# Second MoE: where VectorE makes the second half's lo, beside the third unit's silu weighting and product

**Trace summary.** How to read it: one execution, slowest core, us unless ns; L and a number is a source line. 1 busy time by engine, 2 the same in 40 slices (tenths; PEclk the granted TensorE clock), 3 DMA queues, 4 the chain that set the end, 5 groups by cost and what they waited for, 6 DMA issues and landing times.

```text
span 445.8 us, 8543 instructions
## 1 busy us (share of the span) xinstructions
PE 438.1 (98%) x2822; PEld 372.9 (84%) x2822; DVE 282.6 (63%) x538; ACT 209.7 (47%) x393; POOL 176.8 (40%) x173
## 2 busy tenths in 40 slices
PE   8999999999999999999999999999999999999997
PEld 4688888888888888778778897978888888888886
DVE  6646765555555489976986687674555555555546
ACT  5763434343354333453367667764433443443432
POOL 5226522122124135588779676540221222212210
PEclk9999999999999999999999999999999999999999
DMA  7415343345744020000002333430434334334202
GB/s 254 132 51 167 108 139 103 87 134 155 229 123 123 27 71 1 3 1 2 1 1 76 80 104 87 124 105 11 142 94 124 104 96 128 97 94 129 95 22 96
DMA packets 46667, 41.49 MB, mean 93 GB/s; under 512 B 4320, under 2 KB 37360, under 8 KB 46640
## 3 DMA queue, kind: packets, MB, share of 16 engines
q1 hardware_dynamic: 46336, 40.92, 30.7%
q10 hardware_dynamic: 304, 0.21, 0.2%
HBM read 39.94 MB, written 1.18 MB: 92 GB/s over the span
## 4 chain that ended last, share of the span: by engine, by line
PE 81%; DVE 8%; POOL 4%; issue 3%; ACT 2%; DMA 1%; DVEq 0%; ACTq 0%; POOLq 0%; SPq 0%
PE ps L504 25%; PE ps L508 25%; PE ps L506 25%; DVE y L1342 2%; DVE att L1606 2%; PE ps L863 1%; PE ps L899 1%; PE ps L539 1%; DVE stats L1332 1%; POOL gu_lo L1753 1%; DMA x<-in_x 1%; POOL d_lo L1765 1%; POOL f L1844 1%; POOL rstd L1741 1%; PE ps L909 0%
## 5 line engine op out<-in xcount | busy, mean ns | idle before, releaser
L504 PE MATMUL ps<-yT_hi,gu_hi 128*128 128x512 f32 (+1 forms) x292 | 115.7, 396 | 0.4 <-DVE yT_lo L1357 0.4
L508 PE MATMUL ps<-yT_lo,gu_hi 128*128 128x512 f32 (+1 forms) x292 | 114.8, 393 | 0.0
L506 PE MATMUL ps<-yT_hi,gu_lo 128*128 128x512 f32 (+1 forms) x292 | 114.7, 393 | 0.0
L1458 DVE TENSOR_TENSOR hT_lo<-hid,hT_hi 128x512 fp32r<-128x512 f32 x71 | 64.7, 911 | 69.2 <-ACT hT_hi L1135 63.6
L504 PE MATMUL ps<-d_hi,hT_hi 128*128 128x256 f32 x320 | 90.9, 284 | 0.0
L506 PE MATMUL ps<-d_hi,hT_lo 128*128 128x256 f32 x320 | 90.5, 283 | 0.0
L508 PE MATMUL ps<-d_lo,hT_hi 128*128 128x256 f32 x320 | 90.4, 283 | 0.0
L1765 POOL TENSOR_TENSOR d_lo<-raw_d,d_hi 128x256 fp32r<-128x256 f32 x48 | 39.7, 828 | 113.9 <-ACT d_hi L1046 113.9
L1757 POOL TENSOR_TENSOR gu_lo<-raw_gu,gu_hi 128x512 fp32r<-128x512 f32 x32 | 42.1, 1317 | 87.8 <-ACT gu_hi L1040 86.6
L1441 DVE TENSOR_TENSOR sw<-sg,bc 128x512 f32<-128x512 f32 x63 | 45.7, 726 | 44.1 <-ACT sg L1105 44.1
L1105 ACT ACTIVATE sg<-ps 128x512 f32<-128x512 f32 x71 | 42.4, 597 | 55.8 <-PE ps L508 54.9
(11 more groups left out here) (167 smaller groups left out, 608.6 us busy)
## 6 DMA issues: line engine op xcount, KB each, us to landing
bc<-comb_T SPq DMA_DIRECT2D x64, 256.0 KB, 3.5
raw_gu<-in_Wg SPq DMA_DIRECT2D x32, 128.0 KB, 3.0
raw_gu<-in_Wu SPq DMA_DIRECT2D x32, 128.0 KB, 2.9
raw_d<-in_Wd SPq DMA_DIRECT2D x32, 128.0 KB, 2.1
raw_gu<-in_fc_w SPq DMA_DIRECT2D x16, 128.0 KB, 2.2
raw_d<-in_fc_w SPq DMA_DIRECT2D x16, 128.0 KB, 2.3
x<-in_x SPq DMA_DIRECT2D x4, 256.0 KB, 4.1
cos_t<-in_cos_t SPq DMA_DIRECT2D x4, 256.0 KB, 3.9
```

Of the source, the lines that this page charges most:

```text
L504: nc.tensor.matmul(dst, w_hi, m_hi, start=start, stop=False, skip_group_check=True)
L506: nc.tensor.matmul(dst, w_lo, m_hi, start=False, stop=False, skip_group_check=True)
L508: last = nc.tensor.matmul(dst, w_hi, m_lo, start=False, stop=stop, skip_group_check=True)
L1458: nc.vector.tensor_tensor(hT_lo[:, j, slot], hid[:, j], hT_hi[:, j, slot].bitcast(F32), ALU.subtract).then_inc(hlo_done, 1)
```

**Timings so far.**

| | before |
|---|---|
| time, median of 3 runs (lowest to highest) | 447.77 us (447.55 to 448.45) |
| the profiled execution, its own time | 447.77 us |
| its span | 445.8 us |
| PE busy | 438.1 us (98%) |
| DVE busy | 282.6 us (63%) |
| ACT busy | 209.7 us (47%) |
| granted TensorE clock | 1.0 of full speed |
| share of the chain of waits that ended last | PE 81%, DVE 8%, POOL 4%, issue 3%, ACT 2% |

**Reference program.**

```python
# _L0_ffn_ref, with h = layernorm(x), 1024 tokens, H=256, IM=128, E=16 experts, K=8
shared = jax.nn.silu(h @ sWg) * (h @ sWu) @ sWd
router_logits = h @ gate_w.T
routing_weights = jax.nn.sigmoid(router_logits)
topk_w, topk_idx = jax.lax.top_k(routing_weights, K)
topk_w = topk_w / (jnp.sum(topk_w, axis=-1, keepdims=True) + 1e-06)
topk_w = topk_w * SCALE
comb = jnp.zeros((T, E), h.dtype).at[jnp.arange(T)[:, None], topk_idx].add(topk_w)
g = jnp.einsum('th,ehi->eti', h, Wg)
u = jnp.einsum('th,ehi->eti', h, Wu)
eo = jnp.einsum('eti,eih->eth', jax.nn.silu(g) * u, Wd)
routed = jnp.einsum('eth,te->th', eo, comb)
return (shared + routed).reshape(orig_shape)
# the block
x = x + 0.5 * ffn(layernorm(x)); x = x + attn(layernorm(x)); x = x + 0.5 * ffn(layernorm(x))
```

**Patch.** In VectorE's program of the second mixture, the two subtractions of `rest_of_tokens` that make the second half's `yT_lo` stood behind the weighted silu and the product with up of the third early unit. They now stand ahead of both, and ahead of the waits of that unit. Nothing else moves, and no instruction is added or taken away.

```diff
@@ -1428,6 +1428,8 @@
                     q, u = unit_of(n, j, h, part), up_unit_of(n, j, h, part)
                     if place == "early" and (h, n - n0) == (0, 1):
                         normalise(3 * m, of_half(1), x, rstd, True)
+                    elif place == "early" and (h, n - n0) == (0, 2):
+                        rest_of_tokens(3 * m, 1)
                     dve.wait_ge(act_done, q + 1)
                     if old(n) or h == 1:
                         dve.wait_ge(hlo_done, q - 1)
@@ -1445,8 +1447,6 @@
                     nc.vector.tensor_tensor(hid[:, j], weighted[:, j], ps[:, 2 + j, :], ALU.mult).then_inc(hid_done, 1)
                     if ending:
                         first_half[3 * j]()
-                    elif place == "early" and (h, n - n0) == (0, 2):
-                        rest_of_tokens(3 * m, 1)
                     elif place == "early" and (h, n - n0) == (0, 3):
                         combination(m, 1)
```

**After the run.** Change in run time: +0.13%.

The changed kernel takes 448.67 us (median of 22 runs, 448.18 to 449.03), against 447.80 us for the kernel before (median of 22 runs, 447.44 to 448.48). The ratio is 1.0013, with a 95% interval of 1.0007 to 1.0019. So it is slower by 0.13%, about 0.6 us of 447.8 us (0.3 to 0.9 us by the interval); the medians themselves are 0.87 us apart. The profiled execution took 448.67 us as well; its span is 446.5 us, against 445.8 us before.

A forecast was written before the change was run, and what follows sets the result against it. TensorE, busy 98% of the span, was taken as the bound. It would run 0.33 us early, then stand about 1 us: net 0.65 us lost, not given back, for 448.4 us, range 447.6 to 449.1 us.

The forecast's parts named there:

- at most 0.33 us were to be won: TensorE's one wait, at the second half's logits held by yT_lo: start possible at 298.37 instead of 298.70.
- hid end 1.85 us later: VectorE, third unit: sw and hid come behind the subtractions, so hid ends at about 299.9 instead of 298.05.
- its 0.28 us of slack: ScalarE: the time its sigmoid waited for TensorE, its only slack, so the fourth unit's silu comes 1.57 us later.
- 0.84 us of idle time ahead of the top 8: VectorE: idle time before the choice of the top 8, which therefore starts only 0.73 us later.
- stand for about 1 us: TensorE's wait ahead of the weights' transposition and the fourth unit's down product, after running 0.33 us early: net 0.65 us lost.
- the first: More slack on ScalarE or VectorE between 300 and 308 us absorbs the late silu; 0.33 us stay won: 447.45 us.
- The one in which late weights would hold up the second half's experts: Late top 8 also delays the weights' way through memory: some 449.2 us; slower by over 0.2%, chance 0.27.

**Why the prediction was right.**

The main cause of the outcome: the two subtractions, moved ahead, made the third unit's product with up (hid) 1.9 us later (its end 299.98 instead of 298.05), and ScalarE's fixed order carried that to the router's weights, for which TensorE then stood about 1 us. With ScalarE's sigmoid of the logits taken ahead of its copy of that hid, and VectorE and TensorE as in the changed kernel, the time fell from 448.67 us to 447.71 us (ratios to the kernel before 1.0013 and 0.9994, intervals apart), and in the trace the work from the third unit's silu to the output became 1.02 us shorter. The same move of the sigmoid in the kernel before gave 447.92 us (ratio 1.0003, 0.9994 to 1.0012), so it is no gain by itself.

Point by point, with the times as the traces have them (the changed kernel's trace starts 0.05 us off, as the third unit's silu shows, 295.96 instead of 295.91, so each "later" below holds 0.05 us that the change didn't cause):

- The forecast said that at most 0.33 us were to be won, where the logits waited for yT_lo. They now start 0.11 us behind the matmul ahead of them, where they started 0.45 us behind it before. That is 0.33 to 0.34 us, as forecast.
- It said that the subtractions would start at 297.25 and hid end 1.85 us later. It ended 1.93 us later; VectorE started on yT_lo at 297.37, not 297.25.
- It said that ScalarE would pass this on through copy, table load, sigmoid, table load and silu, less its 0.28 us of slack, for 1.57 us. The silu came 1.66 us later (303.86 instead of 302.20). The change of function is paid twice in this chain: each table load took 1.28 us, and with the gaps around it 1.32 us passed from the copy's end (300.64) to the sigmoid's start (301.96). By the Trainium skill, "ScalarE activation tables: per-element evaluation and per-set limits", the section "What a function is on this engine", two functions in different sets are one table load of 1283 ns apart. The trace agrees, with 1.28 us for each load. The Trainium skill's "ScalarE: Activation LUTs", section "What ACT_TABLE_LOAD costs", adds a drain and makes it about 2.66 us for every switch. By that page's figure, an estimate, the sigmoid would have started 1.34 us later behind the copy than it did. The trace doesn't agree: from the copy to the sigmoid it was 1.32 us and from the sigmoid to the silu 1.31 us (302.55 to 303.86), and here the measurement decides.
- It said that 0.84 us of idle time ahead of the top 8 would take up part, leaving 0.73 us. The top 8 starts at 305.82 instead of 305.09: 0.73 us, for 1.66 us less 0.84 us is 0.82 us, and it now starts 0.08 us ahead of the end of the fourth unit's hid before it (305.90), with which it overlaps. That the number agrees to the hundredth is luck: the silu was later than forecast by about as much as this overlap, which the forecast had left out, and without the 0.05 us of the trace's start it is 0.68 us.
- It said that TensorE would stand for about 1 us ahead of the transposition of the weights and of the fourth unit's down product. The transposition starts 0.92 us behind the matmul ahead of it (307.12), where it was 0.23 us before: 0.69 us more. The down product starts 0.69 us behind the transposition, where it was 0.37 us: 0.32 us more. Together that is 1.01 us. Less the 0.33 us, it is 0.68 us, against 0.65 us forecast.
- It said that nothing behind would give it back. From the down product (308.00 before, 308.73 changed) to the output it is 134.48 us before and 134.49 us changed.

The time itself was forecast at 448.4 us; 448.67 us were measured, 0.27 us more and 0.87 us over the median of before, while the interval of the ratio puts the difference at 0.3 to 0.9 us. The 0.69 us that the traces show from the third unit's silu to the output lie inside.

Of the two other ways that the forecast named, the first needed more slack on ScalarE or VectorE than was read, with the 0.33 us kept, for 447.45 us. The slack was as read; the 0.33 us were kept only with ScalarE's sigmoid moved too, where they are seen in the trace (447.71 us, with an interval of the ratio that includes 1). The one in which late weights would hold up the second half's experts on their way through memory didn't happen: from the down product to the output TensorE's work took as long as before (134.49 against 134.48 us).

The dose fits as well. With the weighted silu (sw) made ahead of the two subtractions, hid was late by 1.1 us instead of 1.9 us, and the kernel took 447.82 us (ratio 0.9999, 0.9990 to 1.0008). That interval just overlaps the changed kernel's, but in the trace the work from the silu to the output is 0.75 us shorter than there. Taken alone this fits lateness on VectorE too; what tells the two apart is the move of the sigmoid, which left VectorE's order and hid as they were in the changed kernel and took the loss away.

**What to carry to other kernels.**

Before an operation is moved ahead on an engine, follow what it pushes back through the order of the other engines as far as the next thing that the bottleneck waits for, and take off each idle time on the way: here 1.9 us of delay met 0.28 us and 0.84 us of slack, and what was left was larger than the 0.33 us to be won. If an operation waits for its operand anyway, put it behind work that fits into that wait: here sw took the place of 0.58 us of idle time, and the subtractions behind it lost nothing. On an engine that works in a fixed order, an operation that depends on the late result shouldn't stand ahead of one that doesn't: the sigmoid needed nothing of the third unit's product, and taking it ahead of the copy took the whole loss away. In the kernel before, where hid was not late, the same move gained nothing.

**What the runs showed of the hardware that was not expected.**

The profile's column of idle time counts less than the bottleneck lost. TensorE's new waits are shown as 0.53 us of idle time, while the starts of its instructions say 1.01 us: the matmuls there overlap (0.40 us each, started every 0.23 us), so the end of the last one hides 0.17 us of the first wait, and the second wait, between the transpositions and the down product, is hidden but for 0.09 us behind the 0.60 us in which the transpositions count as busy. The same holds of the wait that the change took away: 0.18 us by the column, 0.33 us by the starts. Where instructions overlap as these do, the distances between starts are what to add up.

A table load didn't wait for the operand of the sigmoid that needed it. With the sigmoid taken ahead of the copy in the changed kernel, the load ran from 297.69 to 298.97 and the sigmoid started only at 299.87, when the logits were there, so the load cost nothing. In the changed kernel itself, with the late copy ahead of it, the load stood in the chain with its full 1.28 us.
